# Attention's first halves in another order, local maxima in two compact banks, last batch kept on chip

**Profile.** The page is one execution under the profiler, slowest core; times in us unless marked ns, Lnnn a source line. Parts: engine busy times, 40 slices in busy tenths (PEclk is TensorE's granted clock), DMA queues, the critical chain, the costliest instruction groups (busy, mean ns, idle before and its releaser), DMA issues. The chain is left out here.

```text
span 499.6 us, 8733 instructions
## 1 busy us (share of the span) xinstructions
PE 432.9 (87%) x3226; PEld 271.7 (54%) x3226; DVE 303.5 (61%) x702; ACT 239.1 (48%) x478; POOL 61.7 (12%) x83
## 2 busy tenths in 40 slices
PE   5787798999999999999998878945999998968991
PEld 5486664666657675757544843323555565653331
DVE  8336556676677766676715236676655657662856
ACT  1210255565655655664767036667514341315654
POOL 9500000131001000101001100000452211100000
PEclk9795589999999999999999999975999999999995
DMA  6289554655685677755112130000000000003002
GB/s 205 80 257 261 200 162 124 177 129 136 197 234 139 161 210 184 219 115 151 52 49 88 48 86 1 1 0 2 0 1 0 1 1 1 2 0 87 0 1 85
DMA packets 37307, 48.04 MB, mean 96 GB/s; under 512 B 5072, under 2 KB 26192, under 8 KB 36688
## 3 DMA queue, kind: packets, MB, share of 16 engines
q1 hardware_dynamic: 37264, 47.47, 34.1%
HBM read 26.75 MB, written 19.14 MB: 92 GB/s over the span
## 5 line engine op out<-in xcount | busy, mean ns | idle before, releaser
L530 DVE TENSOR_REDUCE a_mx<-a_work 128x2 f32<-128x512 f32 (+1 forms) x192 | 124.4, 688 | 54.1 <-PE a_work L726 54.0
L609 ACT ACTIVATE a_probs<-a_st 128x512 f32<-128x512 f32 x192 | 103.8, 600 | 35.5 <-PE a_st L641 23.2
L726 PE MATMUL a_work<-a_kst,a_qbd 128*128 128x256 f32 (+1 forms) x512 | 98.0, 309 | 3.4 <-DMA a_qbd<-scratch_parts 3.4
L726 PEld LDWEIGHTS a_work<-a_kst,a_qbd 128*128 128x128 f32 x512 | 84.0, 208 | 29.0 <-issue 13.0
L641 PE MATMUL a_st<-a_qbd,a_kst 128*128 128x512 f32 x128 | 51.3, 420 | 2.1 <-ACT a_probs L609 2.1
L661 PE MATMUL a_pv<-a_probs,a_vx 128*32 128x256 f32 x512 | 40.9, 391 | 0.4 <-ACT a_probs L609 0.4
L491 POOL TENSOR_TENSOR a_o_nrm<-a_o_val,a_o_rec 128x512 f32<-128x512 f32 x8 | 10.2, 1277 | 169.4 <-DMA a_o_rec<-scratch_r 134.4
L168 PE MATMUL a_pv<-const 128*128 128x128 f32 x220 | 27.5, 288 | 3.7 <-DMA const<-in_const 3.7
L645 PE MATMUL a_st<-a_qbd,a_kst 128*128 128x512 f32 x64 | 29.2, 482 | 1.5 <-ACT a_probs L609 0.9
L1325 DVE TENSOR_TENSOR r_masked<-r_s,const 128x1024 f32<-128x1024 f32 x16 | 19.5, 1216 | 17.8 <-PE r_s L1466 17.8
L168 PEld LDWEIGHTS a_pv<-const 128*128 128x128 f32 x220 | 26.9, 204 | 4.1 <-DMA const<-in_const 3.7
(11 more groups left out here) (174 smaller groups left out, 645.3 us busy)
## 6 DMA issues: line engine op xcount, KB each, us to landing
a_kst<-scratch_parts SPq DMA_DIRECT2D x16, 512.0 KB, 4.3
a_qbd<-scratch_parts SPq DMA_DIRECT2D x64, 128.0 KB, 4.6
scratch_parts<-a_khi SPq DMA_DIRECT2D x16, 256.0 KB, 3.1
scratch_parts<-a_qhi SPq DMA_DIRECT2D x16, 256.0 KB, 3.5
scratch_o<-a_o_raw SPq DMA_DIRECT2D x8, 512.0 KB, 2.8
scratch_parts<-a_klo SPq DMA_DIRECT2D x8, 256.0 KB, 3.0
scratch_parts<-a_qlo SPq DMA_DIRECT2D x8, 256.0 KB, 3.7
a_o_rec<-scratch_r SPq DMA_DIRECT2D x8, 256.0 KB, 3.4
```

The lines of the kernel that those rows point to most:

```text
L530: nc.vector.tensor_reduce(mx[:, AJ * qt + j:AJ * qt + j + heads, g], bank[:, :].rearrange("p (h k) -> p h k", h=heads), AX_X, ALU.max).the ...
L609: nc.scalar.activation(probs[n % 4][:, 512 * half:512 * (half + 1)], st[m % 3][:, :], ACT.Exp, scale=A_SCALE).then_inc(probs_ready, 1)
L726: ins = pe.matmul(bank[:, width * i:width * (i + 1)], q[:, g, j + i, at:at + P], k[:, g, own], start=True, stop=True)
```

**Timings so far.**

- median of 3 runs: 506.66 us (502.32 to 507.14)
- the profiled execution, its own time: 501.34 us
- its span in the profile: 499.6 us
- mean granted TensorE clock: 0.935 of full speed
- TensorE matmuls busy: 432.9 us (87%)
- VectorE busy: 303.5 us (61%)
- ScalarE busy: 239.1 us (48%)
- GpSimd busy: 61.7 us (12%)
- first score matmul of attention: 55.84 us from the start
- first matmul of the feed-forward stage: 291.07 us from the start

**Computes.**

```python
def _mha(x, w_in, b_in, w_out, b_out, num_heads):
    qkv = x @ w_in.T + b_in
    q, k, v = jnp.split(qkv, 3, axis=-1)          # 16 heads of 8
    scores = jnp.einsum('...qhd,...khd->...hqk', q * dh ** (-0.5), k)
    probs = jax.nn.softmax(scores, axis=-1)
    out = jnp.einsum('...hqk,...khd->...qhd', probs, v).reshape(lead + (L, E))
    return out @ w_out.T + b_out

g = _mha(x, ...)                                   # rows of 256 tokens
xb = x.reshape(Bn, sub_num, sub_len, E)            # windows of 16 tokens
l = _mha(xb, ...).reshape(Bn, Sn, E)
fused = jnp.concatenate([g, l], axis=-1) @ w_f.T + b_f
x = x + fused                                      # of layernorm(x)
```

**Patch.**

- Local maxima are no longer taken from the reloaded parts but from plain FP32 copies of the projections in SBUF: queries in two tensors that hold one window of each pair and zeros in the other (`q_of`), keys spread over 8 heads with the rows of other heads at zero (`kbd`, "diagonal" events, by VectorE for the first half and GpSimd for the rest). A half then needs 2 banks, of 256 columns read each, instead of 8 of 512.
- These copies lie where the constants and weights of later stages are loaded; that load moves to half 12.
- The begin: layernorm of unit 0 by ScalarE; the global projection (unit 1) before the local (unit 0); unit 1's parts stored by SyncE's queue, unit 0's by ScalarE's; 11 of the 16 maxima steps of half 1 run within half 0, the rest of them ahead of it; other zeroing order; ScalarE takes a share of it.
- Copies out of banks ("take", "evac") are put behind the next pair of exponentials in local halves; minus maxima sit in rows 30 and 31 and not 24 and 25.
- The last batch: two matmuls against 0/1 matrices bring denominators and values into layout ("pack"), VectorE divides; no DRAM trip. Layernorm of units 0 to 2 for the next stage is on ScalarE.

```diff
-    banks = [16 if kind_of(v) == "g" else 8 for v in range(HALVES)]
+    banks = [16 if kind_of(v) == "g" else 2 for v in range(HALVES)]
...
+    for v in range(4, HALVES, 2):
+        add(v - 3, 0, ("diagonal", v))
+    add(12, 2, ("rest",))
...
-    for b in range(BATCHES):
-        add(2 * b + 2, 1, ("o_store", b))
+    for b in range(BATCHES - 1):
+        add(2 * b + 2, 2, ("o_store", b))
...
-    ev = [("awake", 20), ("xt", 0)] + [("proj", 0, part) for part in "kqv"] + [("load", 0)]
-    ev += [("proj", 1, part) for part in "kqv"] + [("load", 1), ("load", 2), ("awake", 36)]
-    ev += maxima(0) + [("minus", 0), ("shift", 0)] + maxima(1) + [("minus", 1), ("shift", 1)]
+    add(HALVES - 1, 3, ("pack", HALVES - 2))
+
+    ev = [("awake", 12), ("xt", 0), ("proj", 1, "k"), ("proj", 1, "q"), ("take", 1, "k"), ("proj", 0, "k"), ("take", 1, "q")]
+    ev += [("proj", 0, "q"), ("take", 0, "k"), ("take", 0, "q"), ("diagonal", 0), ("proj", 0, "v"), ("take", 0, "v"), ("load", 1)]
+    ev += [("std", p) for p in range(1, UNITS)] + [("awake", 6)] + maxima(0) + [("proj", 1, "v"), ("minus", 0), ("shift", 0)]
+    ev += [("load", 0), ("place", 0), ("take", 1, "v"), ("diagonal", 2), ("load", 2), ("normalise", 1), ("awake", 6)]
+    ev += maxima(1)[:5]
...
+        if v == 0:
+            ev += [("minus", 1), ("xt", 1), ("shift", 1), ("place", 1)] + maxima(2)
+            for part in "kqv":
+                ev += [("proj", 2, part), ("take", 2, part)]
+            ev.append(("minus", 2))
+            more.setdefault((1, 0), [])[:0] = [("shift", 2), ("place", 2)]
...
-    early = [("next_stats", p) for p in range(last)] + [("next_norm", p) for p in range(last)]
-    early += [("awake", 12)] + [("next_xt", p) for p in range(last)]
-    at = tail.index(("evac", HALVES - 1)) + 1
-    tail.insert(tail.index(("fuse", BATCHES - 1)), ("awake", 28))
-    ev += tail[:at] + early + tail[at:] + [("next_stats", last), ("next_norm", last), ("awake", 14), ("next_xt", last)]
+    ev += [("next_stats", p) for p in range(last)] + [("evac", HALVES - 1)] + [("next_std", p) for p in range(last)]
+    ev += [("awake", 4), ("pack", HALVES - 1), ("awake", 4), ("fuse", BATCHES - 2)] + [("next_norm", p) for p in range(last)]
+    ev += [("awake", 3), ("fuse", BATCHES - 1), ("next_stats", last), ("next_norm", last)]
+    ev += [("next_xt", p) for p in range(last)] + [("awake", 6), ("next_xt", last)]
...
+            def window_maxima(bank, u, b, n):
+                pe.wait_ge(*diagonal_ready(2 * u + 2 * b))
+                pe.wait_ge(q_copied, u + 2)
+                rows = slice(64 * n, 64 * n + 64)
+                for t in range(2):
+                    for i in range(2):
+                        for j in range(4):
+                            pair = (HT * b + P * t) // (2 * WIN) + j
+                            first = P * t + 2 * WIN * j + WIN * i
+                            out = bank[32 * j:32 * j + 32, P * t:P * (t + 1)].rearrange("p (h k) -> p h k", h=AH // 2)
+                            ins = pe.matmul(out, q_of[i][rows, pair, :, :].rearrange("p w t -> p (w t)"), kbd[rows, :, first:first + WIN],
+                                            start=(i == 0), stop=(i == 1), skip_group_check=True)
+                return ins
...
+                elif e[0] == "pack":
+                    v = e[1]
+                    bank = fill(e)
+                    pe.wait_ge(picks_ready, 1)
+                    pe.wait_ge(o_evacuated, v + 1)
+                    own = slice(HT * (v % 2), HT * (v % 2 + 1))
+                    for n, pick in enumerate((pick_den, pick_val)):
+                        for a, rows in enumerate((slice(0, 96), slice(96, P))):
+                            ins = pe.matmul(bank[rows, HT * n:HT * (n + 1)], pick[:, rows], o_raw[:, a, own], start=True, stop=True)
+                    ins.then_inc(work_mm, 1)
```

More of the change, by code:

```diff
@@ L175 @@
 HT = UT // 2
-EARLY = ("proj",)
 def unit_of(v):
@@ L260, in attention_stage @@
     first_chunk = [sum(chunks[:v]) for v in range(HALVES + 1)]
-    first_bank = [sum(banks[:v]) for v in range(HALVES + 1)]
+    takes = [e for e in events if e[0] == "take"]
+    place_of = {e[1:]: n + 1 for n, e in enumerate(e for e in takes if e[2] != "v")}
+    v_place = {e[1]: n + 1 for n, e in enumerate(e for e in takes if e[2] == "v")}
+    max_count = {e: n + 1 for n, e in enumerate(e for e in events if e[0] == "max")}
     keys = []
@@ L295, in attention_stage @@
         lo = {k: sb(f"a_{k}lo", [P, UT], F32R) for k in "kq"}
-        mx = sb("a_mx", [P, 2 * AJ, AG])
+        later = lambda name, first, n: mem[name][:, first:first + n]
+        kbd = later("w_rest", 0, AH // 2 * HT).rearrange("p (h t) -> p h t", h=AH // 2)
+        q_of = [later("const", P + UT * i, UT).rearrange("p (n w t) -> p n w t", w=2, t=WIN) for i in range(2)]
+        k_all = later("const", P + 2 * UT, UT)
+        in_head, own_head = sb("a_in_head", [P, AH]), sb("a_own_head", [P, AH // 2])
+        mx, mx_l = sb("a_mx", [P, 2 * AJ, AG]), sb("a_mx_l", [P, 2, AH])
         ml = sb("a_ml", [P, 2 * AJ, 2, AG], F32R)
@@ L363, in read, with max_step, diagonal_ready, parts_of @@
             if kind == "max":
-                return max_done, first_bank[key[1]] + key[2] + 1
+                return max_done, max_count[key]
+            if kind == "pack":
+                return o_packed, key[1] - (HALVES - 2) + 1
             return {"xt": ln.xt_ready, "next_xt": ln_next.xt_ready, "shift": mrow_ready, "fuse": x_done}[kind], key[1] + 1
[L367 to L371, removed]
+        def max_step(n):
+            return n // 8, n % 8 // 2, 2 * (n % 2)
+        def diagonal_ready(v):
+            return (diagonal_first, 1) if v == 0 else (diagonal_later, v // 2)
+        def parts_of(u, k):
+            if u > 0:
+                return hi[k][:, :], lo[k][:, :]
+            first = (o_raw[:, 0, :], o_raw[:, 1, :]) if k == "k" else (o_val[:, :], o_rec[:, :])
+            return tuple(t.bitcast(F32R) for t in first)
+        def parts_done(u):
+            return (first_stored, 96) if u == 0 else (parts_stored, 96 * u)
+        def store_parts(eng, u, k, stored):
+            n = "kq".index(k)
+            high, low = (t.bitcast(F32) for t in parts_of(u, k))
+            scratch = dram["parts"][u % 2][n].rearrange("(h r) t -> h r t", r=32)
+            eng.wait_ge(hi_ready, place_of[u, k])
+            for r in ((0, 2), (0, 1))[n]:
+                eng.dma_start(scratch[:, 8 * r:8 * r + 8, :], high).then_inc(stored, 16)
+            eng.wait_ge(lo_ready, place_of[u, k])
+            r = (1, 2)[n]
+            eng.dma_start(scratch[:, 8 * r:8 * r + 8, :], low).then_inc(stored, 16)
         @block.sync
@@ L386, in _ @@
                 for which in range(2):
[L387 to L390, removed]
+                    dst = dram["parts"][kind][which].rearrange("(h r) t -> h r t", r=32)
+                    for row, n, at in ((2, 6, 24), (0, 2, 30)):
+                        src = dram["aux"][kind, which, row:row + n]
+                        sp.dma_start(dst[:, at:at + n, :], bass.AP(src.tensor, src.offset, [[0, AH], [UT, n], [1, UT]])
+                                     ).then_inc(aux_set, 16)
             for e in events:
-                if e[0] == "proj" and e[2] != "v":
+                if e[0] == "take" and e[2] != "v" and e[1] > 0:
                     _, u, k = e
-                    n = "kq".index(k)
-                    if u >= 2 and n == 0:
+                    if u >= 2 and k == "k":
                         for b in range(2):
                             sp.wait_ge(qk_loaded[2 * b + u % 2], 80 * (u // 2))
[L398 to L404, removed]
+                    store_parts(sp, u, k, parts_stored)
                 elif e[0] == "load":
@@ L484, in _ @@
                     ins.then_inc(bias_added, 1)
+                    by_row = ln.ident.rearrange("p (j r) -> p j r", j=AJ)
+                    for j in range(AJ):
+                        den_rows, last_row = by_row[:, j, 24:27], by_row[:, j, 27:28]
+                        each_dim = lambda rows: bass.AP(rows.tensor, rows.offset, [list(rows.ap[0]), list(rows.ap[1]), [0, AD]])
+                        nc.gpsimd.tensor_copy(pick_den[:, 24 * j:24 * j + 24].rearrange("p (g d) -> p g d", d=AD), each_dim(den_rows))
+                        nc.gpsimd.tensor_copy(pick_den[:, 96 + 8 * j:96 + 8 * j + 8].rearrange("p (g d) -> p g d", d=AD),
+                                              each_dim(last_row))
+                    nc.gpsimd.tensor_copy(pick_val[:, 0:96].rearrange("p (j r) -> p j r", j=AJ), by_row[:, :, 0:24])
+                    nc.gpsimd.tensor_copy(pick_val[:, 96:P].rearrange("p (j r) -> p j r", j=AJ), by_row[:, :, 0:8]
+                                          ).then_inc(picks_ready, 1)
+                elif e[0] == "diagonal" and e[1] > 0:
+                    v = e[1]
+                    pool.wait_ge(k_copied, v // 4 + 1)
+                    pool.wait_ge(own_ready, 1)
```

(81 more changed lines are left out.)

174 lines of the change are left out of this document (121 added, 53 removed).

**Effect.** New time over old: 0.9614, so faster.

The changed kernel takes 484.55 us (median of 4 runs, 483.01 to 489.43) against 505.02 us for the kernel before, measured beside it. The ratio is 0.9614, with a 95% interval of 0.9526 to 0.9702: some 20 us faster, 4%. 42 us were forecast. The profiled execution of the changed kernel took 489.43 us, its span is 487.5 us; it is the longest of the four.

A forecast was written before the change was run, and what follows sets the result against it. TensorE was taken to bound attention from 72.5 to 260 us, chains through DRAM its begin and end. Gains of 18 + 13 + 11 = 42 us from 506.7 gave 465; predicted 466 us, range 455 to 480.

The forecast's parts named there:

- The begin: Start of attention: first scores at about 32 us instead of 55.8, half 1 near 54 instead of 72.5; 18 us gained.
- The middle: Attention from 72.5 to 260 us, bound by TensorE: 2.4 us saved in each of six local halves, 13 us taken.
- The end: From attention's last copy to the next stage's first matmul, 21.3 us: replacement takes 2 to 3 us; 11 us gained.
- The way to a loss: GpSimd's key spreading slows VectorE, maxima 5 us later in seven local halves, begin gains nothing: 518 us; chance of slower 0.02.

The follow-up runs named there:

- the changed kernel's repetition: The changed kernel measured once more with no edit, beside the first group of follow-up kernels: 486.83 us, ratio 0.9606 to the kernel before.

**Why the gain was half of the forecast.**

The forecast was 466 us, some 42 us less than before, within 455 to 480; measured was 484.55 us, 20 us less. The direction was right and the amount twice too large. The main cause of the gain is that attention's first scores start some 19 us earlier (55.84 to 37.29 us) and its last batch needs no trip through DRAM (7 to 9 us). The main cause of the miss is the middle, halves 1 to 14, where 13 us were expected and 10.6 us were lost: a late load ahead of a store stalls half 13 by 7.3 us, half 1 became 3.9 us longer, and the halves 2 to 12, which held most of the expected saving, became only 0.4 us shorter.

1. **The begin, 18 us: right in sum, with two errors that cancelled.** The first scores were expected at 32 us and half 1 at 54 us instead of 72.5. They came at 37.29 and 52.81 us: 19.8 us gained. The first scores came 5 us later than thought, since the reload of half 0's operands, issued from 26.4 us, released them only at 37.3 us. Half 0 took 15.5 us where 22 were expected, some us more than the 16.7 of before. That the two offset each other was luck. The cause of the gain was tested in part: with local maxima back in the old form, which needs the reload, the first scores came at 44.28 us, where the changed kernel's repetition had 35.5. So the compact form gives 8.8 us, and the rest of the change 11.6 us (55.84 to 44.28). This rest wasn't taken apart. It holds the new order, the second store queue, the new zeroing, and the big loads that left the begin: before the change they stood just ahead of the transfer that places half 0's minus maxima. That transfer took 12.1 us from its issue, and 4.2 us in the new order with old maxima, where these loads are gone and the reload of half 2 comes behind it. What this is worth wasn't tested; TensorE waited for it only 0.42 us.

2. **The middle, 13 us: the step that failed.** It held that TensorE bounds this stretch, and that every local half shrinks by 2.4 us, the difference between 8 old banks of local maxima (5.0 us) and 2 new ones (2.6 us). In the halves 2 to 12 TensorE's busy time fell by 5.8 us, less than half of what six such halves should save, and its idle time rose by 5.4 us, so that 0.4 us were left: the six local halves became 1.6 us shorter together, the five global ones 1.2 us longer, 0.8 of it in half 3. Three things stood against the forecast.
   - *The prices.* 5.0 us was a group's busy time through its count, and the group held banks at half clock too. At full clock an old bank takes 0.39 us from start to start (203.76 to 204.15 us), so 8 take 3.2; a new one takes 1.01 us, so 2 take 2.0. The difference is 1.2 us and not 2.4. Six local halves then save 7 us and not 14. The new matmuls use 64 rows and 32 columns of the array each. The Trainium skill says, in "TensorE: Matmul & The Clock Gate", section "Why this matters for your kernels", that a single matmul of K = 32 takes as long as one of K = 128, and that the gain lies in tiles that run at once; the trace agrees as far as it goes, with 64 rows and not 32: 32 records of 64 rows took 1.01 us and 16 records of the products with v, on 128 rows, 0.57 us, so 32 and 36 ns each: half the rows made a record hardly shorter.
   - *Their place.* Both banks stood in chunk 0 of a half, ahead of the shift matmul, for whose result ScalarE stood idle 2.92 us instead of 1.40 before the change. Local halves without projections went from 9.6 to 9.4 us. With one bank a chunk and nothing else altered, these went down to 8.4 to 9.0 us, the six local halves together by 5.2 us, and the kernel from 486.83 to 480.61 us.
   - *Half 1.* It took 25.4 us instead of 21.5. Beside the maxima of half 3 VectorE has the copies of the keys and queries there. TensorE waits 0.7 us for one of them and 2.2 us for unit 2's layernorm (1.1 us before), and the granted clock of the half is 0.87 instead of 1.00. Over the 6.4 us right behind the second wait the granted clock was 0.56. By an estimate from that number, the same work would have taken 3.6 us at full clock, 2.8 us less: the larger part of the loss is the clock that fell after the waits. With the old local maxima, and so without the copies, half 1 took 22.06 us at a clock of 1.00. With the layernorm moved later in the half the wait moved along (2.39 us). That the compact form causes this loss is shown; which of the copies, GpSimd's work beside VectorE or their timing does is not.

3. **The late load: not seen, and the other step that failed.** The diff moved 2.3 MB of loads from the begin to half 12, and the forecast gave that no price, and no reason why it should cost nothing. They were issued in SyncE's queue 1.0 and 0.5 us ahead of the store of a batch's outputs. The store landed after 10.9 us instead of 2.8; ScalarE waited 5.3 us for it and TensorE 4.1 us for ScalarE; then TensorE ran at the lower clock for about 6 us. Half 13 took 21.7 us instead of 14.4. With those loads issued some 10 us later, behind the reload of the outputs and of the reciprocals, it took 14.39 us and the kernel 478.04 us instead of 486.83. The Trainium skill, in "DMA: Bandwidth & Descriptors", section "Queues, rings and completion order", states that on each DMA engine descriptors are consumed in ring order. The trace agrees with that: the loads landed 5.0 and 10.2 us after their issue, and the store 1.2 us behind the second of them.

4. **The end, 11 us: right in kind, too large by 2 to 4 us.** From the first scores of half 15 to the next stage the stretch shrank by 7.1 us, and putting the last batch's trip back cost 9 us. The forecast took 2 to 3 us for what replaces the trip. It was 5.0 us from the last copy to the product (0.6 us copy, 2.3 us of matmuls, 1.76 us reciprocal), and the same matmuls for the local part of the batch stand inside half 15, where they take TensorE 2.3 us.

5. **The way to a loss: hardly there.** The forecast named one: GpSimd's spreading of the keys slows VectorE and holds up the maxima of seven local halves by 5 us each. The spreading takes 7.3 us each time, but VectorE's reductions of global maxima kept their mean of 687 ns, and the local halves didn't grow. Two short things were slower beside it: instructions of the sequence for the minus maxima (up to 0.4 us each instead of 0.2), and a layernorm of four tiles (1.28 to 1.33 us instead of 1.11). In half 1 both stand ahead of the matmuls that TensorE waits for, so a small part of the loss there may be of this kind. The main losses were the load's place and half 1's low clock.

In sum, by the traces: -19.8 (begin and half 0), +3.9 (half 1), -0.4, +7.3 (half 13), -0.2, -7.1 (end), +4.2 (later stages, partly of this execution alone) make -12.1 us, from a span of 499.6 to 487.5 us. The medians differ by 20 us. Both profiled executions lie at an edge of their kernel's runs: the one before is shorter than all its timed runs (501.34 us against 502.32 to 507.14), the one after is the longest of its own (489.43 us in 483.01 to 489.43).

**What to carry to other kernels.**

A bulk load that nothing needs for another 50 us isn't free where it is issued: look at what transfer is issued right behind it on the same queue, and who waits for that one. At its old place the same load stood just ahead of another transfer, which took 12.1 us from issue to release. Price a replaced group of matmuls by the distance from one start to the next at full clock, not by the group's busy time through its count. And when work is made smaller but kept in one lump, ask what stands behind the lump in the program order of the other engines: here spreading two banks over two chunks gave 5.2 us in the halves 2 to 12, which the change itself had shortened by 0.4. Last, a stretch in which one engine is busy all the time shrinks with that engine's work only until the waits of the others show.

**What was not expected of the hardware.**

- A wait of 4.1 us on TensorE at 227.8 us, in a stretch that had run at full clock for 150 us, was followed by some 6 us at the lower level (0.61 of full clock over 232 to 240 us). The half lost 7.3 us for a wait of 4.1. In half 1 of the changed kernel a wait of 2.2 us was followed by the lower level too (0.59 over 56 to 64 us), while the waits of 1.1 us before the change and of 1.3 us with old maxima, at the same layernorm, left the half at 1.00.
- The reciprocal on VectorE takes 1.76 us for 128x256 elements read from a `work` bank, where a product of the same size from there takes 0.42 us; the 128x64 reciprocal in the other layout took 0.545 us. The four times longer row costs three times as much, and two of these sit in the end of the kernel.
- Spreading the keys over 8 heads takes GpSimd 7.3 us (0.93 us for each 128x256) and VectorE 2.18 us for the same eight.
